# Six small changes around the engine waits of a four-layer graph network kernel

## The chip, the cores and the metric

The kernel runs on one NeuronCore of one Trainium2 chip. The metric is the device time of one execution in microseconds. An execution is also profiled; its instruction trace gives the rows below. TensorE multiplies, VectorE (DVE), ScalarE (ACT) and GpSimd (POOL) do element-wise work, and the SyncE queue (SP) issues the transfers.

## The reference

Input x has shape (64, 128, 128): 64 batches, 128 nodes, 128 features, fp32. Four graph layers follow one another, each with a residual and a layer norm:

```python
x = _layernorm(x + _L0_gnn_ref(x, adj, ...))   # two graph convolutions, then four LSTMs
x = _layernorm(x + _L1_gnn_ref(x, adj, ...))   # A_hat x, two dense layers with batch norm
x = _layernorm(x + _L2_gnn_ref(x, ..., adj, src, dst))   # edge attention over 256 edges
x = _layernorm(x + _L3_gnn_ref(x, adj, adj, W1, W2, W3)) # three convolutions with adj*adj
```

Layer 0 computes relu(adj (x Wg0 + b)) and the same again with Wg1, and then, for p = 1 to 4, the last state of an LSTM over windows of p nodes. Layer 1 is a batch norm of x W1 + b1 over all rows, ReLU, times W2, and a second batch norm. Layer 3 is two products with ReLU and one without.

## The kernel before, in words

The 64 batches are 16 groups of 4, so a tile of one group is 128 partitions by 512 columns. Where precision asks for it an fp32 operand is split in a high and a low part in fp32r and multiplied in three products (`mm3`, lines 108 to 112); elsewhere one fp32 product is used, which stands as two records in the trace. Every engine's order of work is written out by hand; semaphores tie the engines together.

**Front block** (`front`, from line 253). In slot i (line 670) TensorE does, each for the group that is so far: the adjT product of hw (line 677), the gate products of the p = 1 cell (`from_x`), h times Wg1, xw times adjT, and at last the input product with Wg0 of group i (`mm_each`, line 118, all in bank 0). VectorE casts a chunk of weights (lines 519 and 520) before it adds the bias of a group (line 351), and does the sorting of the edges between. The SyncE queue loads the inputs xts through two buffers (line 817): group i + 2 after the product of group i, and weights between. Then come the cells of p = 2 to 4 (line 576 for VectorE, 706 for TensorE): gates by three products each, ScalarE's sigmoids and tanhs (line 759), VectorE's cell and state (`state`, line 526), GpSimd's low parts of the result (line 368).

**First dense layer** (`l1_first`, line 891) starts inside the last windows of the LSTM. For each group GpSimd adds the parts of H (`total`), TensorE transposes them (`turn`, line 934), VectorE adds them to X (`add`, 991) and takes the statistics (`count`, 996 and 878), GpSimd takes the root (`roots`), VectorE forms -mean times rstd (`shift`, 1003), ScalarE normalises (`norm_a`, 969, four instructions) or, for the groups that are not in `ON_ACT` (11, 13, 15), VectorE does (1019). Then TensorE multiplies by ahat (118), ScalarE copies (963), TensorE multiplies by W1 (956), ScalarE adds the bias (984), VectorE takes statistics (1010). PREPARED and SHIFT (line 574) say after which cell of the last window the first four groups are counted and shifted. The logarithm of the edge weights (987) stands in slot 12. `coefs` forms the batch norm's scale and shift, and `keep_busy` gives TensorE five dummy products.

**Second dense layer** (`l1_second`, 1054) is a block of its own: ScalarE's ReLU (1079), TensorE's product (1117), VectorE's bias and statistics (1095, 1091), and in the third group an early square root (1083), which loads the table for line 1085. A block begins when all engines have ended the one before.

**Layers 2 and 3** (`l2_l3`, `l3`). Layer 3 works through ORDER (1549) in each slot; stage (3, k) is the W2 product in four parts, (4, 0) the W3 product (`product`, s == 4), (5, 0) a transpose, LAST the product with the squared adjacency and the residual, NEXT the norm of an earlier group into `res` and out.

Of the kernel before, what the change touches and what calls it, by code (L numbers as in the profile page):

```python
# [30 lines left out]
GB = 4  # L31
# [106 lines left out]
def build(nc, x, xt, adj, gnn_w, lstm_w, whole_w, late_w, vecs, bg0, bg1, src, dst, out):  # L138
    with ExitStack() as ctx:
# [33 lines left out]
        with nc.sbuf_tensor("H", [128, 2, NG, T, GB], F32R, side="right") as m.H:  # L173
            at1 = -(-nc.sbuf_base // 32) * 32
            m.pre1 = pre1.enter_context(nc.sbuf_tensor("pre1", [128, 2, B, T], F32))
            front(nc, m, at0, at1, x, xt, adj, gnn_w, lstm_w, whole_w, late_w, vecs, bg0, bg1, src, dst)
        with nc.sbuf_tensor("pre2", [128, B, T], F32, side="right") as m.pre2:
            with pre1:
                l1_second(nc, m)
            l2_l3(nc, m, out)  # L180
# [71 lines left out]
def front(nc, m, at0, at1, x, xt, adj, gnn_w, lstm_w, whole_w, late_w, vecs, bg0, bg1, src, dst):  # L252


    with ExitStack() as ctx:
# [8 lines left out]
        def early(name, shape, dt=F32, over=0):  # L264
# [14 lines left out]
        hs = sb("hs", [128, 2, 2, 512], F32R)  # L279
        perm = sb("perm", [128, ET, E])  # L280
# [35 lines left out]
            "xw", "h", "hw", "H_hi", "H_lo", "w_hi", "w_lo", "lbias")]  # L316
        made, dv, pe_s, rooted, chained = sem("su_made"), sem("su_dv"), sem("su_pe"), sem("su_root"), sem("su_chain")
# [6 lines left out]
        l1 = l1_first(nc, m, ctx, at2, cells, gate_act, h_hi, H_done)  # L324
        END = SKIPS, cells.turns(SKIPS) - 1
# [8 lines left out]
        SETUP_BANK = 5  # L334
        SLOTS = NG + 4
# [18 lines left out]
        with nc.Block() as block:  # L354
            @block.gpsimd
            def _(pool):
# [75 lines left out]
            def _(v):  # L432
# [109 lines left out]

                for i in range(SLOTS):
# [22 lines left out]
                    if live(i, 0):  # L566
                        v.wait_ge(prod[0], i + 1)
                        if i == 0:
                            v.wait_ge(bias_in, 32)

                        wait(v, prod[1], i)
                        with_bias(xw, ps[:, 0, :], bg0b).then_inc(xw_ready, 1)

                PREPARED, SHIFT = {(0, 1): 0, (1, 0): 1, (2, 0): 2, (3, 0): 3}, {(1, 0): 0, (1, 1): 1, (2, 1): 2}
                summed, last = 0, None
                for c in later_cells:
# [3 lines left out]
                    if last and c.tanh_at < 2:  # L580
# [4 lines left out]
                        if here == (1, 0):  # L585
                            l1.add(v, 1)

# [21 lines left out]
                    last = c  # L609
                state(last)  # L610
# [3 lines left out]
                l1.coefs(v)  # L614

            @block.tensor
            def _(pe):
# [51 lines left out]

                for i in range(SLOTS):  # L670
# [73 lines left out]
                keep_busy(nc, m, 7, 5)  # L744

            @block.scalar
            def _(act):
# [46 lines left out]
                for k in range(1, l1.SLOTS):  # L794
                    l1.scalar(act, k)

# [94 lines left out]
def l1_first(nc, m, ctx, at, cells, gate_act, h_hi, H_done):  # L891
# [5 lines left out]
    def sem(name):  # L897
# [7 lines left out]
    power = sb("c_power", [128, GB])  # L905
    st1 = sb("c_st1", [128, 2, NG, 6])
# [6 lines left out]
    summed, turned, added, counted, gathered, guarded, ready, shifted, normed_a, normed_v = [sem(f"c1_{n}") for n in (  # L913
        "summed", "turned", "added", "counted", "gathered", "guarded", "ready", "shifted", "normed_a", "normed_v")]
# [6 lines left out]
    ON_ACT = tuple(range(11)) + (12, 14)  # L921
# [15 lines left out]
    def tensor(pe, k):  # L937
        if k < NG:
# [3 lines left out]
            else:  # L942
                pe.wait_ge(normed_v, k + 1 - on_act)
# [28 lines left out]
    def scalar(act, k):  # L972
# [33 lines left out]
    def vector(v, k):  # L1006
# [5 lines left out]
        if g < NG:  # L1012
# [13 lines left out]
    def coefs(v):  # L1026
        v.wait_ge(judged, 2 * NG)
        batch_coef(nc, v, root, Chain(v, chs), [st1[:, t, :, :].rearrange("p g s -> p (g s)") for t in range(2)],
                   m.vec[:, V_G1:V_G1 + 2], m.vec[:, V_BE1:V_BE1 + 2], m.bn1[:, 0, :], m.bn1[:, 1, :], mv1, tmp, spread)

# [12 lines left out]

    def root_of(pool):
# [5 lines left out]
    r.begin, r.total, r.roots, r.root_of = begin, total, roots, root_of  # L1050
# [3 lines left out]
def l1_second(nc, m):  # L1054

    with ExitStack() as ctx:
        def sb(name, shape, dt=F32):
            return ctx.enter_context(nc.sbuf_tensor(name, shape, dt))

        def sem(name):  # L1060
            return ctx.enter_context(nc.semaphore(name))

        st2 = sb("c_st2", [128, NG, 6])
        tmp = sb("c_tmp2", [128, 8])
        pre1 = m.pre1[:, :, :, :].rearrange("p k (g b) t -> p k g (b t)", b=GB)
        pre2 = m.pre2[:, :, :].rearrange("p (g b) t -> p g (b t)", b=GB)
        ps = m.ps

        hid = sb("c_hid", [128, 2, 2, GN])
        relu, prod, kept2, counted2, rec2, root2, chs2, early_root = [sem(f"c2_{n}") for n in (  # L1070
            "relu", "prod", "kept", "counted", "rec", "root", "chain", "early")]
        with nc.Block() as block:
            @block.scalar
            def _(act):
                for i in range(NG):

                    wait(act, prod, i - 1)
                    for t in range(2):
                        nc.scalar.activation(hid[:, i % 2, t, :], pre1[:, t, i, :], ACT.Relu, bias=m.bn1[:, 1, t:t + 1],
                                             scale=m.bn1[:, 0, t:t + 1]).then_inc(relu, 1)  # L1080
# [3 lines left out]
                act.wait_ge(rec2, 1)  # L1084
                nc.scalar.activation(tmp[:, 4:5], tmp[:, 3:4], ACT.Sqrt).then_inc(root2, 1)

            @block.vector
            def _(v):
                def count(g):
                    v.wait_ge(kept2, g + 1)  # L1090
                    nc.vector.bn_stats(st2[:, g, :], pre2[:, g, :]).then_inc(counted2, 1)

                for g in range(NG):
                    v.wait_ge(prod, g + 1)
                    nc.vector.tensor_scalar(pre2[:, g, :], ps[:, g % 2, :], m.vec[:, V_B2:V_B2 + 1],
                                            None, ALU.add).then_inc(kept2, 1)
                    if g:
                        count(g - 1)
                count(NG - 1)
                v.wait_ge(counted2, NG)  # L1100
                chain = Chain(v, chs2)
# [634 lines left out]
```

## Time and profile before

| What | Value |
|---|---|
| median of 3 runs | 793.62 us (793.55 to 793.71) |
| profiled execution, device time | 793.36 us |
| its span, first to last instruction | 791.6 us |
| TensorE busy | 746.7 us (94%), granted clock 0.993 |
| VectorE busy | 574.8 us (73%) |
| ScalarE busy | 474.8 us (60%) |
| GpSimd busy | 207.8 us (26%) |
| moved by DMA | 17.37 MB |

The device time lies 1.76 us above the span. TensorE's busy time counts an instruction from its start to its modelled end, so neighbours overlap and 94% doesn't mean that it works at its peak. The stages by time from the span's start: front with p = 1 to about 105 us, the longer windows to about 319, first dense layer to 377, second to 413, layer 2 to about 560, layer 3 to the end.

### The profile page before, as it was taken

Reading aid. Unit: us, or ns where it says so; the run is one execution under the profiler, and the core shown is the slowest. Engines: PE = TensorE matmul, PEld = TensorE weight load, DVE = VectorE, ACT = ScalarE, POOL = GpSimd, SP = SyncE. Lnnn points to the kernel's source line nnn. Section 1 sums busy time; section 2 is a strip of 40 time slices with the busy share of each in tenths; the row PEclk is TensorE's granted clock in tenths of the full one; section 3 lists DMA queues with packets and bytes.
Section 4 is the critical chain, followed back from the end, with each engine's and each line's share of the span. In section 5 each row is a group of like instructions: output and inputs, shape, how many; then the busy total and the mean of one; then the engine's idle time right before and its main releaser. Section 6 shows DMA issues by size and latency. Waiting matters only on the chain. (4 is left out here: it accounts for less than half of the span.)

```text
span 791.6 us, 12008 instructions
## 1 busy us (share of the span) xinstructions
PE 746.7 (94%) x4361; PEld 621.7 (79%) x4361; DVE 574.8 (73%) x1447; ACT 474.8 (60%) x847; POOL 207.8 (26%) x259
## 2 busy tenths in 40 slices
PE   6999999999999999998996998999899999999994
PEld 6899978899998887664344887889788888888883
DVE  3899867767777788997577788699555656665655
ACT  1666677666775657787766776256655444444442
POOL 3344422221110052771002686133200101010100
PEclk9999999999999999999999999999999999999998
DMA  5222080000000000000000000000000000101001
GB/s 167 84 66 59 14 235 9 0 1 1 1 1 1 0 1 1 1 0 1 0 1 0 1 2 2 1 1 2 1 1 14 14 27 14 27 14 28 14 27 40
DMA packets 16778, 17.37 MB, mean 22 GB/s; under 512 B 1616, under 2 KB 11472, under 8 KB 16720
## 3 DMA queue, kind: packets, MB, share of 16 engines
q1 hardware_dynamic: 16720, 16.61, 7.2%
q8 instruction: 35, 0.57, 0.3%
q14 instruction: 23, 0.19, 0.1%
HBM read 12.41 MB, written 4.19 MB: 21 GB/s over the span
## 5 line engine op out<-in xcount | busy, mean ns | idle before, releaser
L759 ACT ACTIVATE gates<-ps,lbias 128x512 f32<-128x512 f32 (+1 forms) x252 | 147.6, 636 | 14.6 <-PE ps L112 11.2
L368 POOL TENSOR_TENSOR H<-hf,H 128x512 fp32r<-128x512 f32 (+1 forms) x36 | 50.1, 1391 | 177.8 <-DVE H L538 177.8
L110 PE MATMUL ps<-H,lstm 128*128 128x512 f32 (+1 forms) x252 | 94.3, 374 | 0.5 <-ACT gates L759 0.5
L112 PE MATMUL ps<-H,lstm 128*128 128x512 f32 (+1 forms) x252 | 92.7, 368 | 0.0
L111 PE MATMUL ps<-H,lstm 128*128 128x512 f32 (+1 forms) x252 | 92.6, 368 | 0.0
L750 ACT ACTIVATE tanc<-cell 128x512 f32<-128x512 f32 (+1 forms) x72 | 41.9, 582 | 68.0 <-DVE cell L601 56.7
L532 DVE TENSOR_TENSOR hf<-gates,tanc 128x512 f32<-128x512 f32 (+1 forms) x72 | 47.7, 663 | 38.5 <-ACT tanc L750 28.5
L124 ACT ACTIVATE f_h<-ps 128x512 fp32r<-128x512 f32 x64 | 38.3, 598 | 58.7 <-PE ps L112 58.7
L130 DVE SCALAR_TENSOR_TENSOR f_h<-ps,f_h 128x512 fp32r<-128x512 f32 x64 | 44.3, 692 | 33.0 <-ACT f_h L124 33.0
L110 PE MATMUL ps<-hs,lstm 128*128 128x512 f32 (+1 forms) x144 | 52.0, 361 | 2.5 <-DVE hs L541 2.5
L886 POOL TENSOR_SCALAR f_mv<-f_mv 128x4 f32<-128x4 f32 x15 | 3.4, 229 | 190.9 <-DVE f_mv L878 190.9
L110 PEld LDWEIGHTS ps<-H,lstm 128*128 128x128 f32 x252 | 47.5, 189 | 7.6 <-POOL H L368 0.9
L112 PEld LDWEIGHTS ps<-H,lstm 128*128 128x128 f32 x252 | 47.5, 188 | 7.7
L110 PE MATMUL ps<-f_a,late 128*128 128x512 f32 x128 | 52.4, 410 | 0.5 <-DVE f_a L131 0.5
L111 PEld LDWEIGHTS ps<-H,lstm 128*128 128x128 f32 x252 | 47.5, 189 | 6.7
L112 PE MATMUL ps<-hs,lstm 128*128 128x512 f32 (+1 forms) x144 | 51.4, 357 | 0.0
L111 PE MATMUL ps<-hs,lstm 128*128 128x512 f32 (+1 forms) x144 | 51.4, 357 | 0.0
L112 PE MATMUL ps<-f_a,late 128*128 128x512 f32 x128 | 50.4, 394 | 0.0
L111 PE MATMUL ps<-f_a,late 128*128 128x512 f32 x128 | 50.2, 392 | 0.0
L131 DVE TENSOR_TENSOR f_ax<-ps,f_ax 128x512 fp32r<-128x512 f32 x16 | 11.1, 692 | 34.4 <-ACT f_ax L124 34.4
L118 PEld LDWEIGHTS ps<-gnn,gates 128*128 128x128 f32 x256 | 32.3, 197 | 4.3 <-DVE gates L351 3.0
L118 PE MATMUL ps<-gnn,gates 128*128 128x128 f32 x256 | 33.0, 282 | 2.5 <-DVE gates L351 2.5
(249 smaller groups left out, 1992.9 us busy)
## 6 DMA issues: line engine op xcount, KB each, us to landing
fc<-in_xt SPq DMA_DIRECT2D x16, 256.0 KB, 2.7
out<-f_res SPq DMA_DIRECT2D x32, 128.0 KB, 1.9
lraw<-in_lstm_w SPq DMA_DIRECT2D x8, 256.0 KB, 3.0
late_raw<-in_late_w SPq DMA_DIRECT2D x8, 96.0 KB, 3.2
whole<-in_whole_w SPq DMA_DIRECT2D x1, 576.0 KB, 3.5
gnn<-in_gnn_w SPq DMA_DIRECT2D x1, 192.0 KB, 2.5
row_i<-in_src SPq DMA_DIRECT2D x1, 128.0 KB, 3.1
bg0b<-in_bg SPq DMA_DIRECT2D x1, 64.0 KB, 3.1
```

Of the source, the lines that this page charges most:

```text
L110: nc.tensor.matmul(out, wh, xh, start=start, stop=False)
L111: nc.tensor.matmul(out, wh, xl, start=False, stop=False)
L112: return nc.tensor.matmul(out, wl, xh, start=False, stop=stop)
L118: last = nc.tensor.matmul(o, x, w, start=True, stop=True)
L124: return nc.scalar.activation(out, psum, func)
L130: return nc.vector.scalar_tensor_tensor(out=out, in0=psum, scalar=0.0, in1=f32(hi), op0=ALU.max, op1=ALU.subtract)
L131: return nc.vector.tensor_tensor(out, psum, f32(hi), ALU.subtract)
L368: nc.gpsimd.tensor_tensor(lo_, cols(c, hf[:, c.q, 0:c.n]), f32(hi_), ALU.subtract).then_inc(H_done, 1)
L532: vec.tensor_tensor(hf[:, q, 0:c.n], gates[:, q, 3, 0:c.n], tanc[:, q, 0:c.n], ALU.mult).then_inc(h_raw, 1)
L750: nc.scalar.activation(tanc[:, c.q, 0:c.n], cell[:, c.q, 0:c.n], ACT.Tanh).then_inc(tanh_done, 1)
L759: nc.scalar.activation(gates[:, c.q, g, 0:c.n], ps[:, 4 * c.q + g, 0:c.n], ACT.Tanh if g == 2 else ACT.Sigmoid, bias=m.lbias[:, col:col + ...
L886: nc.gpsimd.tensor_scalar(var, var, EPS_NORM, None, ALU.add).then_inc(guarded, 1)
```

## The change

It has these parts.

- Start: VectorE clears a tile `warm` first; TensorE makes two dummy products of it, and then the input products of groups 0 and 1, group 1's in bank 4, before slot 0. The others stay where they were.
- Last windows: the count of group 1 moves from behind cell (1, 0) to behind the state that follows it. The add of group 4 moves from slot 0 of the first dense layer to before the last state.
- Norms: group 11 goes to ScalarE; groups 13 and 15 to GpSimd (`norm_p`), with two passes each.
- The logarithm moves behind the last bias pass, with a square root after it.
- The second dense layer becomes part of the front block. Its tiles lie where they are free, and its early square root goes. ScalarE waits there for the coefficients.
- Layer 3: the W3 product waits for the parts of its input one by one. For the last group the transpose is copied back as fp32 and multiplied by `adj2` in one fp32 product, with no low part; in the last slots VectorE does NEXT before LAST.

```diff
@@ front @@
+        warm = nc.alloc_sbuf_tensor_at("warm", [128, 512], F32, offset=at2)
+        dense2 = l1_second(nc, m, ctx, at2, l1)
+        XW_BANK = (0, 4) + (0,) * (NG - 2)
...
                 for g in range(l1.AHEAD, NG):
                     l1.roots(pool, g)
+                    if g in l1.ON_POOL:
+                        l1.norm_p(pool, g)
...
+                vec.memset(warm[:, :], 0.0).then_inc(warmed, 1)
...
-                PREPARED, SHIFT = {(0, 1): 0, (1, 0): 1, (2, 0): 2, (3, 0): 3}, {(1, 0): 0, (1, 1): 1, (2, 1): 2}
+                PREPARED, SHIFT = {(0, 1): 0, (2, 0): 2, (3, 0): 3}, {(1, 0): 0, (1, 1): 1, (2, 1): 2}
...
+                        if here == (1, 1):
+                            l1.count(v, 1)
...
+                l1.add(v, l1.AHEAD)
                 state(last)
...
                 l1.coefs(v)
+                dense2.vector(v)
...
+                def x_product(i):
+                    pe.wait_ge(landed[i % 2], 16 * (i // 2 + 1))
+
+                    wait(pe, xw_ready, i if i > 1 else 0)
+                    mm_each(nc, ps[:, XW_BANK[i], :], xts[:, i % 2, :], w0).then_inc(prod[0], 1)
+
+                pe.wait_ge(warmed, 1)
+                for _ in range(2):
+                    nc.tensor.matmul(ps[:, 7, :], warm[:, 0:128], warm[:, :], start=True, stop=True)
+                pe.wait_ge(gnn_in, 16)
+                x_product(0)
+                x_product(1)
                 for i in range(SLOTS):
...
-                    if live(i, 0):
-                        if i == 0:
-                            pe.wait_ge(gnn_in, 16)
-                        pe.wait_ge(landed[i % 2], 16 * (i // 2 + 1))
-
-                        wait(pe, xw_ready, i)
-                        mm_each(nc, ps[:, 0, :], xts[:, i % 2, :], w0).then_inc(prod[0], 1)
+                    if live(i, 0) and i > 1:
+                        x_product(i)
...
                 keep_busy(nc, m, 7, 5)
+                dense2.tensor(pe)
...
+                dense2.scalar(act)
@@ l1_first @@
-    ON_ACT = tuple(range(11)) + (12, 14)
+    ON_POOL = (13, 15)
+    ON_ACT = tuple(g for g in range(NG) if g not in ON_POOL)
...
-        if k == NG - 4:
+        if k == NG:
             nc.scalar.activation(m.loga[:, :], m.loga[:, :], ACT.Ln, bias=m.eps_log[:, 0:1]).then_inc(logged, 1)
+            nc.scalar.activation(early[:, :], m.eps_log[:, :], ACT.Sqrt).then_inc(early_root, 1)
...
-        n = k + 2
-        if ON_ACT[-2] - 1 <= n < NG and n not in ON_ACT:
-            v.wait_ge(ready, n + 1)
-            for b, x in enumerate(group4(X[:, n, :])):
-                b += n * GB
-                last = nc.vector.tensor_scalar(x, x, mv[:, b, 0:1], mv[:, b, 1:2], ALU.subtract, ALU.mult)
-            last.then_inc(normed_v, 1)
...
+    def norm_p(pool, g):
+
+        x = X[:, g, :].rearrange("p (b d) -> p b d", b=GB)
+        mean, rstd = [mv[:, g * GB:(g + 1) * GB, k].unsqueeze(2).broadcast_to([128, GB, D]) for k in range(2)]
+        n = ON_POOL.index(g) + 1
+        pool.wait_ge(gathered, g + 1)
+        nc.gpsimd.tensor_tensor(x, x, mean, ALU.subtract).then_inc(centred, 1)
+        pool.wait_ge(centred, n)
+        pool.wait_ge(ready, g + 1)
+        nc.gpsimd.tensor_tensor(x, x, rstd, ALU.mult).then_inc(normed_p, 1)
@@ l1_second @@
-        with nc.Block() as block:
...
-                    if i == 2:
-
-                        nc.scalar.activation(tmp[:, 6:7], m.eps_log[:, :], ACT.Sqrt).then_inc(early_root, 1)
...
+    def scalar(act):
+        act.wait_ge(first.chs, first.scaled_at)
@@ l3 @@
         elif s == 4:
             for t in range(4):
+                pe.wait_ge(lo[3], count(3, max(t, 1), g))
...
             if what == LAST:
-                if live(i, 2):
+                if i == NG + 1:
+                    pe.wait_ge(hi[5], NG)
+                    nc.tensor.matmul(ps[:, LAST_BANK, :], m.adj2[:, :], t3[:, :], start=True,
+                                     stop=True).then_inc(last_prod, 1)
+                elif live(i, 2):
...
-            elif k == 0:
+            elif k == 0 and s != 4:
...
-            if WHOLE_F32[s]:
+            if (s, i - BEHIND[s]) == (5, NG - 1):
+                nc.scalar.activation(t3[:, :], ps[:, BANK[s][k], :], func).then_inc(hi[s], 1)
+            elif WHOLE_F32[s]:
...
-        for what in ORDER:
+        for what in ORDER if i <= NG else (NEXT, LAST):
```

## Rows read from the trace of the kernel before

**Rows 1.** The page's groups: line, engine, operation | busy, mean ns | idle before.

```profile
L110 PE MATMUL ps<-H,lstm 128*128 128x512 f32 (+1 forms) x252 | 94.3, 374 | 0.5 <-ACT gates L759 0.5
...
L110 PEld LDWEIGHTS ps<-H,lstm 128*128 128x128 f32 x252 | 47.5, 189 | 7.6 <-POOL H L368 0.9
```

**Rows 2.** Timeline of the start: start us, duration, engine, line, operation, idle before.

```profile
8.73 2.08 PE L118 MATMUL ps<-gnn,gates 128*128 128x128 f32 x8 [2.54 <-DVE gates L351]
...
10.61 1.91 PE L118 MATMUL ps<-gnn,fc 128*128 128x128 f32 x8
...
12.31 2.18 PE L118 MATMUL ps<-gnn,gates 128*128 128x128 f32 x16
...
15.22 1.06 PE L677 MATMUL ps<-gnn,gates 128*128 128x128 f32 x8
```

**Rows 3.** Timeline of VectorE, ScalarE and TensorE, 294 to 299 us.

```profile
295.43 0.87 DVE L996 BATCH_NORM_STATS2 c_stats<-X 128x6 f32<-128x128 f32 x4
...
295.55 0.63 ACT L750 ACTIVATE tanc<-cell 128x512 f32<-128x512 f32 x1 [3.91 <-DVE cell L601]
...
296.63 0.13 DVE L1003 SCALAR_TENSOR_TENSOR c_below<-c_mv 128x4 f32<-128x4 f32 x1
...
298.61 0.50 PE L110 MATMUL ps<-hs,lstm 128*128 128x512 f32 x1 [1.00 <-DVE hs L541]
```

**Rows 4.** Timeline of ScalarE, one round of the first dense layer.

```profile
336.08 0.60 ACT L963 ACTIVATE c_agg<-ps 128x512 f32<-128x512 f32 x1
...
336.56 1.66 ACT L969 ACTIVATE X<-X,c_below,c_mv 128x128 f32<-128x128 f32 x4
...
338.09 1.27 ACT L984 ACTIVATE pre<-ps,vec 128x512 f32<-128x512 f32 x2
...
339.23 0.61 ACT L963 ACTIVATE c_agg<-ps 128x512 f32<-128x512 f32 x1
```

**Rows 5.** Timeline, 353 to 376 us, and the GpSimd pass of line 1204.

```profile
353.91 1.85 DVE L1019 TENSOR_SCALAR X<-X,c_mv 128x128 f32<-128x128 f32 x4
...
369.33 1.98 PE L956 MATMUL ps<-c_agg,whole 128*128 128x512 f32 x4 [2.29 <-ACT c_agg L963]
...
372.04 3.60 PE L956 MATMUL ps<-c_agg,whole 128*128 128x512 f32 x8
...
L1204 POOL TENSOR_TENSOR X<-X,d_mv x13: 1037/1043/1045, 426.4 to 486.5; 128x512 f32<-128x512 f32 x13
```

**Rows 6.** Timeline, coefficients and the second dense layer's begin.

```profile
379.56 0.16 DVE L871 TENSOR_TENSOR bn<-vec,c_tmp 128x2 f32<-128x2 f32 x1
380.25 2.93 ACT L1079 ACTIVATE c_hid<-pre,bn 128x512 f32<-128x512 f32 x4 [3.88 <-PEq L354]
...
384.67 1.28 ACT L1083 ACT_TABLE_LOAD   x1
...
387.02 4.53 PE L1117 MATMUL ps<-c_hid,whole 128*128 128x512 f32 x10 [0.49 <-ACT c_hid L1079]
```

**Rows 7.** Timeline of the last group's chain.

```profile
777.91 0.50 PE L110 MATMUL ps<-f_h,f_w 128*128 128x512 f32 x1 [1.41 <-DVE f_h L130]
...
782.99 0.69 DVE L131 TENSOR_TENSOR f_s<-ps,f_s 128x512 fp32r<-128x512 f32 x1 [4.11 <-ACT f_s L124]
...
785.06 0.69 DVE L839 TENSOR_TENSOR X<-ps,X 128x512 f32<-128x512 f32 x1 [1.38 <-PE ps L112]
...
786.99 1.09 DVE L1667 TENSOR_SCALAR f_res<-X,f_mv 128x128 f32<-128x128 f32 x4
787.11 0.30 ACT L1649 ACTIVATE f_mv<-f_mv,f_guard 128x4 f32<-128x4 f32 x1 [2.63 <-DVE f_mv L878]
```

**Rows 8.** Timeline of VectorE, 323 to 326 us.

```profile
323.40 0.69 DVE L532 TENSOR_TENSOR hf<-gates,tanc 128x512 f32<-128x512 f32 x1 [0.70 <-ACT tanc L750]
...
325.50 0.68 DVE L991 TENSOR_TENSOR X<-ps,X 128x512 f32<-128x512 f32 x1
```

**Rows 9.** Windows: length, busy us per engine, granted clock, DMA share, GB/s.

```profile
434.00:438.00 4.00, 2.46 (x13) 2.25 (x14) 3.35 (x12) 2.71 (x5) 1.60 (x3) 0.75 0.00 0
```

More of the change, by code:

```diff
@@ L175, in build @@
             m.pre1 = pre1.enter_context(nc.sbuf_tensor("pre1", [128, 2, B, T], F32))
+            m.pre2, = over_pre2(nc, [("pre2_early", [128, B, T], F32)])
             front(nc, m, at0, at1, x, xt, adj, gnn_w, lstm_w, whole_w, late_w, vecs, bg0, bg1, src, dst)
-        with nc.sbuf_tensor("pre2", [128, B, T], F32, side="right") as m.pre2:
-            with pre1:
-                l1_second(nc, m)
+        with nc.sbuf_tensor("pre2", [128, B, T], F32, side="right"):
+            pre1.close()
             l2_l3(nc, m, out)
@@ L912, in l1_first @@
     ps = m.ps
-    summed, turned, added, counted, gathered, guarded, ready, shifted, normed_a, normed_v = [sem(f"c1_{n}") for n in (
-        "summed", "turned", "added", "counted", "gathered", "guarded", "ready", "shifted", "normed_a", "normed_v")]
+    summed, turned, added, counted, gathered, guarded, ready, shifted, normed_a, centred, normed_p = [sem(f"c1_{n}") for n in (
+        "summed", "turned", "added", "counted", "gathered", "guarded", "ready", "shifted", "normed_a", "centred", "normed_p")]
     agged, copied, wide, kept, judged, spread, root, chs, made, logged = [sem(f"c1_{n}") for n in (
@@ L1027, in coefs @@
         v.wait_ge(judged, 2 * NG)
-        batch_coef(nc, v, root, Chain(v, chs), [st1[:, t, :, :].rearrange("p g s -> p (g s)") for t in range(2)],
+        chain = Chain(v, chs)
+        batch_coef(nc, v, root, chain, [st1[:, t, :, :].rearrange("p g s -> p (g s)") for t in range(2)],
                    m.vec[:, V_G1:V_G1 + 2], m.vec[:, V_BE1:V_BE1 + 2], m.bn1[:, 0, :], m.bn1[:, 1, :], mv1, tmp, spread)
+        r.scaled_at = chain.n
     def begin(pool):
@@ L1049, in l1_first @@
     r.add, r.count, r.shift, r.vector, r.coefs = add, count, shift, vector, coefs
-    r.begin, r.total, r.roots, r.root_of = begin, total, roots, root_of
-    return r
[L1054 to L1071, printed above, removed]
-        with nc.Block() as block:
[L1073 to L1080, printed above, removed]
-                    if i == 2:
-                        nc.scalar.activation(tmp[:, 6:7], m.eps_log[:, :], ACT.Sqrt).then_inc(early_root, 1)
[L1084 to L1101, printed above, removed]
-                chain(nc.vector.bn_aggr(tmp[:, 0:2], st2[:, :, :].rearrange("p g s -> p (g s)")))
-                chain(nc.vector.tensor_scalar(tmp[:, 2:3], tmp[:, 1:2], EPS_NORM, None, ALU.add))
-                nc.vector.reciprocal(tmp[:, 3:4], tmp[:, 2:3]).then_inc(rec2, 1)
-                v.wait_ge(root2, 1)
-                chain(nc.vector.tensor_tensor(m.bn2[:, 0:1], m.vec[:, V_G2:V_G2 + 1], tmp[:, 4:5], ALU.mult))
-                chain(nc.vector.tensor_tensor(tmp[:, 5:6], tmp[:, 0:1], m.bn2[:, 0:1], ALU.mult))
-                chain(nc.vector.tensor_tensor(m.bn2[:, 1:2], m.vec[:, V_BE2:V_BE2 + 1], tmp[:, 5:6], ALU.subtract))
-            @block.tensor
-            def _(pe):
-                for i in range(NG):
-                    wait(pe, kept2, i - 1)
-                    for t in range(2):
-                        pe.wait_ge(relu, 2 * i + t + 1)
-                        last = nc.tensor.matmul(ps[:, i % 2, :], whole(m, "L1W2", t), hid[:, i % 2, t, :], start=t == 0,
-                                                stop=t == 1)
-                    last.then_inc(prod, 1)
-                keep_busy(nc, m, 7, 5)
@@ L1563, in bank, with product @@
         return ps[:, FIRST_BANK if (s, g) == (0, 0) else BANK[s][k], :]
-    def product(s, k, g):
+    def product(pe, s, k, g):
         o = bank(s, k, g)
@@ L1594, in first_product @@
         pe.wait_ge(m.normed, 1)
-        product(0, 0, 0).then_inc(prod[0], 1)
+        product(pe, 0, 0, 0).then_inc(prod[0], 1)
     def first_hi(act):
@@ L1630, in tensor @@
                 pe.wait_ge(out_read, NG)
-            product(s, k, g).then_inc(prod[s], 1)
+            product(pe, s, k, g).then_inc(prod[s], 1)
     def scalar(act, i):
```

61 lines of the change are left out of this document (58 added, 3 removed).

## The prediction

> **What bounds the kernel now.** I read the groups of the page first, then the waits of TensorE, then the timeline of each stretch where TensorE waits. Through the recurrent layer TensorE is the bound: the 252 first-of-three products of the H inputs had 0.5 us of idle time before them in all [rows 1]. So what is saved ahead of that layer comes out at its end, and what is saved on another engine inside it is worth nothing unless TensorE waits for it. Outside it there are six places.
>
> At the start [rows 2], TensorE idles 2.54 us for VectorE's bias (it sits behind the first weight casts), then does the adjacency product of group 0 and the input product of group 1. Both run at half rate: eight records take 1.91 to 2.08 us, spaced 0.21, where eight such take 1.06 from 15.22 on, spaced 0.11. That is what the lower of the clock's two levels (1.2 and 2.4 GHz) gives, though the page's granted clock reads full there. The level rises soon after 12.31: the sixteen records from there take 2.18.
>
> In the last windows of the recurrent layer TensorE waits once, 1.00 us, for a state [rows 3]. In the first dense layer VectorE and ScalarE are both full: ScalarE's copy, four normalisations and two bias passes follow one another with no idle time, one round each 3.15 us [rows 4]; TensorE's own round is 3.09 by my count (eight records at 0.11, four transposes at 0.12, four wide records at 0.43). Late in that layer the round breaks twice: VectorE puts in the normalisation of groups 11, 13 and 15, and ScalarE's table load and logarithm leave TensorE idle 2.29 us [rows 5]. Then come the pause for the batch coefficients, the second dense layer with a table load in it [rows 6], and the last group's chain, where everything is latency [rows 7].
>
> **The change, part by part.**
>
> *Start.* The bias of group 0 still waits for the casts, so group 0's adjacency product stays at 8.73. Group 1's input product (10.61 to 12.31) goes into the 2.54 us before it. The order then is: adjacency product, ReLU (0.60, as any 128x512 copy [rows 4]), product with Wg1. Two dummy fp32 products from about 1.3 us keep TensorE at work until it does real products; they take four records of twice 0.43 at the low level [rows 5], 3.4 us, and end near 4.8, when group 0's input may already be there. Such a delay is covered, as VectorE's bias of group 0 ends only at 8.7. If the clock has risen by 8.73, the adjacency product ends 0.89 + 0.17 later, at 9.8; the ReLU starts there (now 10.8, where the product ends) and Wg1's product at 10.45 (now 12.31). Two groups of products (0.89 each) and the input product of group 2 follow without a wait; the first L677 starts near 13.1 to 13.2, not 15.22: 2.0 us. If the clock rises only where it does now, 8.73 to 10.8 stays, Wg1 starts at 11.5, and 0.5 is left. I take 2.0: ahead of 8.73 TensorE will have worked from 1.3 to about 7, where in the run shown it had idled from the start to its first input and again for 2.54. Moved with it: the SyncE queue may load group 3's input some 3 us sooner; it waits for nothing new. The memset is in VectorE's idle first microsecond.
>
> *Count behind the state.* The statistics of group 1 begin at 295.43 and, with their four aggregates, end at 296.63; tanh had ended at 296.18 [rows 3]. Behind the state they give it 0.44 us, all TensorE's: 1.00 becomes 0.56. What is late next: GpSimd's root of group 1 starts 2.6 us later and VectorE's shift may wait a few tenths for it; the following states are needed more than 1 us after they are ready, so I count nothing. Bounds 0 and 0.44.
>
> *Add of group 4 ahead of the last state.* VectorE idles 0.70 there for tanh [rows 8] and the add takes 0.68, so some 0.62 is won and carried through the full rounds: TensorE's and ScalarE's rounds are no longer than VectorE's. Bounds 0 and 0.7.
>
> *Late norms and logarithm.* Three norms leave VectorE. Group 11 goes to ScalarE, which was idle there (its round was without a norm), 13 and 15 to GpSimd: two passes of 1.04 each per group [rows 5] behind its root. The add of group 13 ended at 353.91; with 0.62 less it ends at 353.3, and that of group 15 two rounds later, at 359.6. Its count takes 1.25 (as group 1's [rows 3]), the shift 0.2: ScalarE's norm of group 14 starts at 361.05. Then norm 1.53, two bias passes 1.14, copy 0.60: 364.35. TensorE: four wide records 1.72, product of group 15 0.89: the wide records of group 14 start at 367.0 instead of 372.04. From there to the last statistics nothing is changed. So this stretch gives 5.0 us, the 0.62 included. GpSimd: group 15 is counted at 360.85, its root takes 1.35 (an estimate: a pass of 1.04 and a short add), the norm 2.1: ready at 364.4, wanted at 366.1; group 13 has as much to spare.
> VectorE's one pass over group 11 took 1.85 with GpSimd at work beside it, where four of the same form took 1.09 [rows 5, 7]. The Trainium skill, SBUF — State Buffer, "Who interferes with whom", says that a VectorE instruction with two SBUF inputs, or a tensor_scalar in its two-port mode, and a GpSimd one block each other for the whole instruction. By that rule, with which 1.85 against 1.09 agrees, each norm on GpSimd could hold a shift for 1.04, and at worst the sum below would be 9.6. By the order of the work I count nothing: the shifts fall outside the two norms, and 361.05 for the one that matters lies before the second.
>
> *Pause.* ScalarE is idle for 3.88 before 380.25, so free at 376.37, and the coefficients end at 379.72, 3.35 later [rows 6]. Load 1.28, logarithm 0.51, load 1.28, square root 0.1 before the next can start: 3.17 (0.51 and 0.1 are estimates: 0.60 is what twice the columns take [rows 4]). Hidden, with 0.18 to spare; the cover is the coefficient chain. Cost 0, at worst 0.3.
> The Trainium skill, ScalarE: Activation LUTs, "What ACT_TABLE_LOAD costs", gives 1.28 us and a drain of 1.38 for each switch. By that figure the pause would be 2.6 us longer and the sum 9.1; the trace has the 1.28, and rival 3 weighs the drain.
>
> *One block.* Between coefficients and the first ReLU of the second layer lie 0.53 us (379.72 to 380.25); a semaphore takes some 0.06: 0.47. TensorE's filler ends before, as it starts 5 us sooner. The load of 1.28 with its square root at 384.67 goes; TensorE waited 0.49 for it at 387.02 and lost some 0.2 more around it: 0.7 (bounds 0.5 and 0.8).
>
> *The end* [rows 7]. The last W3 product waits 1.41 us for the fourth part's low half. With a wait per part it follows the W2 product at once: 1.57 (0.16 is the overlap of two records). The low half of the last transpose (0.69, and 0.03 to start it) goes: 0.72. Then VectorE waits 1.38 for three products at a falling clock; one fp32 product of two wide records needs 0.43 + 0.59 and the semaphores 0.09: 0.27. Group 14's output pass (1.09) moves ahead, so the reciprocal waits only for the square root that ends at 787.41, not 787.98: 0.53. Sum 3.1, bounds 2.5 and 3.3. In the 15 other groups the wait per part is met long before.
>
> **Sum.** 2.0 + 0.44 + 5.04 + 0.47 + 0.7 + 3.09 = 11.7. The profiled execution took 793.36 (span 791.6), so 781.6; the median of the runs is 0.26 above it: 781.9.
>
> **The rivals.**
> 1. *GpSimd's norms come late.* For: little slack (1.6). Against: few VectorE instructions with two SBUF inputs are left there. Beyond 1.6 us each microsecond is TensorE's; I estimate half of the layer's gain gone, 2.5: 784.4. Chance 0.12.
> 2. *The clock.* In the four microseconds from 434 TensorE's granted clock was 0.75, half of them at the lower level [rows 9], after a stretch in which it worked with gaps. Events now come at other moments: the fall can vanish (1.7 less, 780.2), come twice (783.6), or the dummy products not raise the clock at the start (783.4). Chance 0.15.
> 3. *Table loads drain.* By the page's rule named above: where ScalarE has to empty before and after each load, the pause grows. In the trace the load at 384.67 lets the next ReLU end before 387.02, when TensorE goes on [rows 6]: 2.35 for load, square root and ReLU (0.8), which leaves no room for 1.38. Place: the pause, 2.6 us, 784.5. Chance 0.03.
> 4. *Slower: the waits in the W3 product stop the weight loads from running ahead.* Sixteen groups with three more waits, 48 in all; from 0.245 us each they eat the whole 11.7. A weight load that no longer hides costs 0.19 [rows 1] and the restart of the stream some 0.1 (an estimate), so 0.29 times 48 is 13.9: 793.62 - 11.7 + 13.9 = 795.8. Against: in the recurrent layer each three products have a wait too, and idle time is 0.5 in 252 [rows 1]. Chance 0.02.
> 5. *Nothing arrives*: the lead of the start is eaten by a later transfer, or the late norms were hidden. TensorE's 2.29 us wait speaks against it. 786 to 790. Chance 0.02.
>
> The forecast has 0.66. Adding up bounds: 0.5 to 2.3 at the start, 3 to 5.7 in the first layer, 0.8 to 1.3 around the second, 2.5 to 3.3 at the end, the clock 1.7 either way. All bad ends at once give 787, all good ones 779; I take 779.0 to 785.8, which takes in rivals 1 to 3. The measurement tells 0.2% (1.6 us) from no change: faster 0.97, same 0.01, slower 0.02.
>
> **What would show it.** The first L677 near 13.2 with all L118 products after 8.7 spaced 0.11; one wait of some 0.56 at the last state; wide products of group 14 about 7.5 us sooner than 372.04 (the leads of start and state included); ScalarE hardly idle between the square root and the first ReLU of the second layer; the last output pass at about 776.5. Wrong would be: TensorE waiting for GpSimd's X, ScalarE late at the first ReLU, or idle time before the W3 products.

## The result, and the profile after

The kernel after takes 781.29 us in the median of four executions (780.95 to 783.01), the kernel before 793.66 beside it: a ratio of 0.985, 95% interval 0.983 to 0.986. The forecast was 781.9. The profiled executions differ by 12.41 us (793.36 and 780.95), where the sum of the terms had 11.7. By the moments at which the same work of TensorE starts in both traces:

| stretch | forecast | measured |
|---|---|---|
| start, to the first adjT product of hw (L677 before, L700 after) | 2.0 | 1.85 |
| count behind the state | 0.44 | 0.36 |
| rest of the recurrent and first dense layers | 5.04 | 5.04 |
| one block | 0.47 | 0.48 |
| second dense layer | 0.7 | 0.73 |
| second graph layer with the attention | 0 | 0.84 |
| the last group | 3.09 | 3.11 |

The timeline of the kernel after, start (start us, duration, engine, line, operation, count, idle before), against [rows 2]:

```profile
1.50 3.78 PE L689 MATMUL ps<-warm 128*128 128x512 f32 x4 [1.50 <-DVE warm L549]
5.08 2.79 PE L118 MATMUL ps<-gnn,fc 128*128 128x128 f32 x16
8.75 1.16 PE L118 MATMUL ps<-gnn,gates 128*128 128x128 f32 x8 [0.88 <-DVE gates L355]
10.59 2.05 PE L118 MATMUL ps<-gnn,gates 128*128 128x128 f32 x16 [0.69 <-ACT gates L799]
...
13.37 1.06 PE L700 MATMUL ps<-gnn,gates 128*128 128x128 f32 x8
```

The adjacency product still starts at 8.7, but takes 1.16 instead of 2.08: the clock is up, and so is its follower's. The missing 0.15: a product behind a wait takes 1.16 to its end and not the 1.06 of one in a full stream, so the ReLU starts at 9.94 and not at 9.8.

The one wait at a state, against [rows 3], and the add of group 4 (320.40) in VectorE's gap ahead of the last state, against [rows 8]:

```profile
294.41 0.69 DVE L538 TENSOR_TENSOR hf<-gates,tanc 128x512 f32<-128x512 f32 x1 [0.63 <-ACT tanc L769]
...
296.21 0.86 DVE L1020 BATCH_NORM_STATS2 c_stats<-X 128x6 f32<-128x128 f32 x4
...
296.35 0.50 PE L110 MATMUL ps<-hs,lstm 128*128 128x512 f32 x1 [0.29 <-DVE hs L547]
...
320.40 0.68 DVE L1015 TENSOR_TENSOR X<-ps,X 128x512 f32<-128x512 f32 x1
```

The wait is 0.29, 0.71 less than the 1.00 of before, though only 0.36 of it arrives at the layer's end: TensorE had lost 0.27 of its lead before it reached the wait (1.85 at the start, 1.58 at the first hs product of this cell at 293.15). Late in the first dense layer, against [rows 5], GpSimd does its two passes of 1.04 (L1069, L1072; four in all) and TensorE's wide products of group 14 come at 364.79, 7.25 sooner:

```profile
353.85 1.04 POOL L1069 TENSOR_TENSOR X<-X,c_mv 128x512 f32<-128x512 f32 x1
354.97 1.04 POOL L1072 TENSOR_TENSOR X<-X,c_mv 128x512 f32<-128x512 f32 x1
...
362.08 1.98 PE L979 MATMUL ps<-c_agg,whole 128*128 128x512 f32 x4 [0.47 <-ACT c_agg L986]
...
364.79 3.60 PE L979 MATMUL ps<-c_agg,whole 128*128 128x512 f32 x8
```

The pause, against [rows 6]:

```profile
369.13 1.28 ACT L1010 ACT_TABLE_LOAD   x1
370.43 0.51 ACT L1010 ACTIVATE loga<-loga,eps_log 128x256 f32<-128x256 f32 x1
370.95 1.28 ACT L1011 ACT_TABLE_LOAD   x1
372.25 0.20 ACT L1011 ACTIVATE c_early<-eps_log 128x1 f32<-128x1 f32 x1
372.32 0.16 DVE L891 TENSOR_TENSOR bn<-vec,c_tmp 128x2 f32<-128x2 f32 x1
372.51 3.70 ACT L1107 ACTIVATE c_hid<-pre,bn 128x512 f32<-128x512 f32 x5
```

Both loads, logarithm and square root follow one another within 0.02 us and are done (372.45) before the coefficients (372.48): covered with 0.03 to spare. The last group, against [rows 7]:

```profile
770.04 0.60 ACT L1674 ACTIVATE f_t<-ps 128x512 f32<-128x512 f32 x1 [2.20 <-PE ps L112]
770.69 0.66 PE L1617 MATMUL ps<-ident,f_t 128*128 128x128 f32 x4 [0.69 <-ACT f_t L1674]
771.38 0.60 ACT L1672 ACTIVATE f_t<-ps 128x512 f32<-128x512 f32 x1 [0.75 <-PE ps L1617]
772.03 1.12 PE L1640 MATMUL ps<-f_t,adj 128*128 128x512 f32 x2 [0.69 <-ACT f_t L1672]
773.20 0.69 DVE L859 TENSOR_TENSOR X<-ps,X 128x512 f32<-128x512 f32 x1 [2.58 <-PE ps L1640]
...
775.24 0.30 ACT L1682 ACTIVATE f_mv<-f_mv,f_guard 128x4 f32<-128x4 f32 x1 [1.75 <-DVE f_mv L898]
775.57 0.18 DVE L1694 RECIPROCAL f_mv<-f_mv 128x4 f32<-128x4 f32 x1 [0.36 <-ACT f_mv L1682]
775.79 1.12 DVE L1700 TENSOR_SCALAR f_res<-X,f_mv 128x128 f32<-128x128 f32 x4
```

No low half stands between transpose and last product, and no output pass between statistics and reciprocal. The last pass starts at 775.79.

The clock in the second graph layer. A window of the kernel before (length, busy us of PE, PEld, DVE, ACT, POOL, then granted clock, DMA share, GB/s), and under it one of the kernel after:

```profile
436.00:440.00 4.00, 3.91 (x24) 3.54 (x24) 2.22 (x10) 1.69 (x5) 3.32 (x4) 0.57 0.00 0
```

After:

```profile
413.00:417.00 4.00, 3.85 (x12) 2.04 (x9) 2.02 (x10) 1.55 (x4) 0.78 (x1) 0.57 0.00 0
```

Each kernel has one fall of 3.41 us to the lower level in the second graph layer, but at another piece of work: before behind group 6's residual branch (ScalarE's pass into `d_z`, with which this layer begins for each group), after behind group 3's.

### The profile page after: what moved, and what is told of

It reads as the page before. It is cut to its first block and busy times, and to the rows that moved or that the text cites. A ratio compares the mean times of both kernels' runs of the same rounds, so it can differ in the third digit from the quotient of the medians.

```text
span 779.2 us, 12001 instructions
## 1 busy us (share of the span) xinstructions
PE 747.8 (96%) x4364; PEld 621.0 (80%) x4364; DVE 572.1 (73%) x1436; ACT 477.0 (61%) x851; POOL 212.3 (27%) x263
## 3 DMA queue, kind: packets, MB, share of 16 engines
HBM read 12.41 MB, written 4.19 MB: 21 GB/s over the span
```

## The experiments

All start from the kernel after. The milestones named are read in each trace against the kernel after (its one profiled execution); what a kernel loses in a stretch is the difference of two milestones, so that a late input or a clock fall elsewhere doesn't enter. The ratios are to the kernel before on the same chip. Their intervals reach 1 to 3 us to either side, and only that of experiment 1 is clear of the kernel after's (12 lies at its edge). So the prices below are readings of one trace each. Numbers in parentheses further down are those of the experiments; code is shown in part, with ... where it is cut.

**1. The start as before.** The dummies are gone, and:

```
-        XW_BANK = (0, 4) + (0,) * (NG - 2)
+        XW_BANK = (0,) * NG
...
-                x_product(0)
-                x_product(1)
...
-                    if live(i, 0) and i > 1:
+                    if live(i, 0):
```

> The kernel after with the start of before: the input products of groups 0 and 1 in their old slots, no dummy products. Theory (every microsecond won ahead of the recurrent layer is carried to the end): the first adjacency product of group 0's second graph layer at 15.2 again instead of 13.37, all later points 1.85 us later than in the kernel after, about 783.1 in all, or up to 0.5 us to either side of that if the fall of the clock in the second graph layer lands elsewhere. Rival (the lead of the start is eaten by a later wait): 781.3.

Ratio 0.988 (0.987 to 0.990), 784.98 us. The first adjT product of hw (L695 here) comes at 16.31, 2.93 later than after, not 1.85. TensorE's timeline of this kernel:

```profile
9.10 2.08 PE L118 MATMUL ps<-gnn,gates 128*128 128x128 f32 x8 [2.90 <-DVE gates L355]
10.97 1.91 PE L118 MATMUL ps<-gnn,fc 128*128 128x128 f32 x8
12.68 2.90 PE L118 MATMUL ps<-gnn,gates 128*128 128x128 f32 x16
```

The transfer that VectorE waits for (`late_raw`) came 0.36 late, and the sixteen records took 2.90 instead of the 2.18 of [rows 2]: the clock rose later beside the same work. The lead stays 2.88 to the end of the first dense layer, so a lead at the start is carried; its size is 1.9 to 2.9 by these two pairs, by the moment of the rise. Two falls in the second graph layer in place of one add 1.37, which makes the 4.25 of the whole.

**2. No dummy products.**

```
-                for _ in range(2):
-                    nc.tensor.matmul(ps[:, 7, :], warm[:, 0:128], warm[:, :], start=True, stop=True)
```

> The kernel after without the two dummy products ahead of the first input; the input products of groups 0 and 1 stay together. Theory (the dummies are what has the clock up by the adjacency product at 8.75): that product and the first product with the second weight run with their records 0.21 apart, the first adjacency product of the second graph layer comes at 14.0 to 14.7 instead of 13.37, and the whole is 0.6 to 1.3 us longer, about 782.3. Rival (the two input products, back to back, raise the clock as early without them): 13.4 and 781.3.

Ratio 0.986 (0.983 to 0.989). The first adjT product of hw comes 0.96 later, at 14.33; the adjacency product starts at 8.79 (after: 8.75) and takes 2.08. So the dummies are worth 0.96 here, and by difference the moved input product the rest.

**3. Two more fillers in the second graph layer.**

```
-                            keep_busy(nc, m, 7, 1)
+                            keep_busy(nc, m, 7, 3 if i == 1 else 1)
```

> The kernel after with two more filler products in the 2.35 us in which TensorE waits at 409.6 to 411.9. Theory (the clock falls at 413.01 because TensorE had stood still in waits before it, and the fall costs 0.72 us between the residual branch of group 3 and that of group 4): no fall in this stretch, the branch of group 4 0.7 us sooner, 780.6 in all; the fillers end at 411.3, ahead of the transposes of group 2. Rival (the fall only moves to a later moment, as it did from 436 to 413 between the two kernels): 780.8 to 781.8.

780.41 us, ratio 0.983 (0.981 to 0.984). The fillers leave 0.64 of the wait of 2.35, and the granted clock is full in all three windows of this kernel from 409:

```profile
409.00:413.00 4.00, 3.36 (x12) 1.52 (x11) 3.58 (x19) 3.20 (x5) 0.54 (x2) 1.00 0.00 0
413.00:417.00 4.00, 2.12 (x11) 1.07 (x9) 2.73 (x12) 2.31 (x6) 1.11 (x3) 1.00 0.00 0
417.00:421.00 4.00, 3.13 (x24) 2.72 (x24) 2.23 (x8) 3.10 (x6) 2.94 (x3) 1.00 0.00 0
```

Group 4's branch comes 0.71 sooner, and nothing is given back. The next fall comes at the end, behind TensorE's last product.

**4. All norms on ScalarE.**

```
-    ON_POOL = (13, 15)
+    ON_POOL = ()
```

> The kernel after with the normalisations of groups 13 and 15 on ScalarE, as the others, and none on GpSimd. Theory (rounds 12 and 13 are short, 2.71 and 3.43 us, because ScalarE has no normalisation of 1.53 in them): round 12 goes back to 3.15, and the normalisation of group 15 pushes the bias passes ahead of the wide products of group 14: these 0.4 to 1.8 us later than 364.79, 782.3 in all. Rival (GpSimd's passes hold VectorE's statistics as long as they save): no change or 0.3 us shorter, 781.0 to 781.3.

Ratio 0.986 (0.985 to 0.988). The wide products of group 14 lose 0.67 within the layer, and the last statistics 0.1 more: within the expectation. GpSimd's share in the gain is 0.7 to 0.8.

**5. The norms of 11, 13 and 15 on VectorE.** Four `tensor_scalar` passes of each group ahead of the count of group k + 4, as before.

> The kernel after with the normalisations of groups 11, 13 and 15 on VectorE again, as before; the logarithm stays in the pause. Theory (in the kernel before, the rounds with such a pass were longer: the one of group 11 took 4.71 instead of 3.16): 1.5 us for group 11 and 1.0 to 1.8 for groups 13 and 15 together; the wide products of group 14 2.5 to 3.3 us later than 364.79, about 784.2 in all. Rival (the logarithm alone had made the late rounds long, and the passes were hidden): under 1 us, 781.3 to 782.3.

Ratio 0.987 (0.985 to 0.989). 2.49 within the layer: 1.55 in the round that has the pass of group 11 (4.72 us, where the kernel after has 3.17), the rest with 13 and 15. Most of the norms' gain is that they left VectorE; where they go is worth 0.8 of it. VectorE's pass over group 11 took 1.86, those over 13 and 15 1.11 and 1.10: half of the 1.55 is that the first of these stood beside GpSimd's sum (1.26, from 351.60), as in the kernel before, where one of its four instructions took 1.09 and the median of all twelve is 0.34.

**6. The logarithm in round 12.**

```
+        if k == NG - 4:
+            nc.scalar.activation(m.loga[:, :], m.loga[:, :], ACT.Ln, bias=m.eps_log[:, 0:1]).then_inc(logged, 1)
         if k == NG:
-            nc.scalar.activation(m.loga[:, :], m.loga[:, :], ACT.Ln, bias=m.eps_log[:, 0:1]).then_inc(logged, 1)
```

> The kernel after with the logarithm and its table load back in round 12 of the first dense layer, and only the early square root in the pause. Theory (ScalarE is full there): its 1.28 + 0.51 us go to the end of the layer, the wide products of group 14 1.3 to 1.8 us later than 364.79, and the pause gives nothing back, as the coefficients set its end: 782.8 in all. Rival (GpSimd's normalisations have made ScalarE idle enough late in the layer): 0 to 0.5, 781.5.

Ratio 0.988 (0.985 to 0.992). Inside the layer it lost 3.51, twice the expectation. TensorE's timeline of this kernel:

```profile
367.73 3.36 PE L979 MATMUL ps<-c_agg,whole 128*128 128x512 f32 x4 [2.29 <-ACT c_agg L986]
370.89 1.40 PE L118 MATMUL ps<-ahat,X 128*128 128x128 f32 x8
372.12 3.60 PE L979 MATMUL ps<-c_agg,whole 128*128 128x512 f32 x8
```

The wait of 2.29 is exactly that of [rows 5] and lengthens round 13 by 1.82 (5.25 against 3.43). Behind it the four wide records took 3.36 instead of 1.98: the granted clock in the window from 368 to 372 is 0.57, and round 14 is 1.68 longer. In the kernel before the same wait was followed by no fall. So the term is 1.82, and 3.5 where the clock joins in.

**7. Count ahead of the state, add in its round.**

```
-                PREPARED, SHIFT = {(0, 1): 0, (2, 0): 2, (3, 0): 3}, ...
+                PREPARED, SHIFT = {(0, 1): 0, (1, 0): 1, (2, 0): 2, (3, 0): 3}, ...
...
-                        if here == (1, 1):
-                            l1.count(v, 1)
...
-                l1.add(v, l1.AHEAD)
                 state(last)
...
-        if r.AHEAD < g < NG:
+        if r.AHEAD <= g < NG:
```

> The kernel after with the statistics of group 1 ahead of the state again, and the add of group 4 in its round instead of ahead of the last state: two stages, read apart. Theory: the last product of a state comes 0.36 us later (that is what the two profiles differ by beside the start), and from there to the wide products of group 14 another 0.6 to 0.7 are lost, carried by full rounds: 782.3 in all. Rivals: the count costs the 0.71 by which the one wait became shorter; the add is worth nothing, because TensorE's rounds of 3.09 are the bound of the layer's middle: 781.7.

Ratio 0.987 (0.984 to 0.990). From the first product of the recurrent layer to its last state product it takes 299.41 us, the kernel after 298.99, all others of this list 298.90 to 298.95: the count is worth 0.42 to 0.51, not the 0.71 of the wait. The wait itself is 1.00 here as before, 0.29 to 0.31 in four of the other twelve traces that count behind the state (the kernel after's among them), and 0.53 to 0.54 in eight; in these four TensorE came to it later. The add is worth 0.74. The start is the surprise, in TensorE's timeline of this kernel and in a window of it:

```profile
1.51 3.78 PE L686 MATMUL ps<-warm 128*128 128x512 f32 x4 [1.51 <-DVE warm L549]
5.08 1.81 PE L118 MATMUL ps<-gnn,fc 128*128 128x128 f32 x8
7.49 1.16 PE L118 MATMUL ps<-gnn,fc 128*128 128x128 f32 x8 [0.59 <-DMA fc<-in_xt]
9.62 1.68 PE L118 MATMUL ps<-gnn,gates 128*128 128x128 f32 x8 [0.97 <-DVE gates L355]
11.99 3.78 PE L118 MATMUL ps<-gnn,gates 128*128 128x128 f32 x16 [0.69 <-ACT gates L796]
```

The window:

```profile
10.00:14.00 4.00, 3.31 (x16) 3.02 (x16) 1.66 (x4) 0.60 (x1) 3.69 (x15) 0.51 0.57 168
```

The start's code is that of the kernel after. Its transfers came later, TensorE waited 0.59, 0.97 and 0.69, and the clock that the dummies had raised fell back; the first adjT product of hw (L697) came at 17.10, 3.72 late, of which 0.87 are the transfers' and 2.85 the clock's. The trace of 6 shows the same (17.26). These waits don't explain the fall: in the trace of 5 they are the same, and the clock stayed up.

```profile
7.58 1.16 PE L118 MATMUL ps<-gnn,fc 128*128 128x128 f32 x8 [0.58 <-DMA fc<-in_xt]
9.72 1.16 PE L118 MATMUL ps<-gnn,gates 128*128 128x128 f32 x8 [0.99 <-DVE gates L355]
11.57 2.05 PE L118 MATMUL ps<-gnn,gates 128*128 128x128 f32 x16 [0.69 <-ACT gates L799]
```

It stayed up in 11 too, with 1.29, 0.99 and 0.69. The executions of 6 took 784.80, 784.84, 788.43 and 790.44 us, those of 7 783.00, 784.09, 786.87 and 787.01; of each the slowest is the one profiled.

**8. One wait for W3, statistics first.**

```
-                pe.wait_ge(lo[3], count(3, max(t, 1), g))
...
-            elif k == 0 and s != 4:
+            elif k == 0:
...
-        for what in ORDER if i <= NG else (NEXT, LAST):
+        for what in ORDER if i <= NG else (LAST, NEXT):
```

> The kernel after with one wait ahead of all twelve records of the W3 product, as before, in all 16 groups, and with the last statistics ahead of the output pass of group 14 on VectorE again. Theory: nothing in the first 15 groups; the first W3 product of the last group 1.57 us later than in the kernel after, and the last output pass another 0.53 later, together 2.1: 783.4. Rival (48 waits keep weight loads from running ahead, so that their loss eats part of the gain): the 15 other groups get shorter without them, by 0.3 us or more in the 199.1 from the first W3 product to that of the last group.

Ratio 0.986 (0.984 to 0.989). Each of the first 15 groups begins its W3 product 0.24 later than in the kernel after, the first (568.18) as the fifteenth (757.27): the waits cost these groups nothing. The last group's begins 1.80 later, so 1.56 are lost there. From there to the end 0.65 more: 0.10 up to the copy of the W3 product (3.10 against 3.00, as a product behind a wait starts its stream more slowly), and 0.55 from the last sum to the end (4.25 against 3.70).

**9. Logarithm and square root in the second dense layer.**

```
-        if k == NG:
-            nc.scalar.activation(m.loga[:, :], m.loga[:, :], ACT.Ln, bias=m.eps_log[:, 0:1]).then_inc(logged, 1)
-            nc.scalar.activation(early[:, :], m.eps_log[:, :], ACT.Sqrt).then_inc(early_root, 1)
...
+            if i == 2:
+                nc.scalar.activation(m.loga[:, :], m.loga[:, :], ACT.Ln, bias=m.eps_log[:, 0:1]).then_inc(first.logged, 1)
+                nc.scalar.activation(tmp[:, 6:7], m.eps_log[:, :], ACT.Sqrt).then_inc(first.early_root, 1)
```

> The kernel after with logarithm and early square root taken out of the pause and put behind the ReLU passes of group 2 of the second dense layer: two table loads in a stretch in which TensorE lives from ScalarE's passes (3.17 us more work there: 1.28 + 0.51 + 1.28 + 0.1). One load with its square root, 1.48 us, had cost TensorE 0.7 in the kernel before, so 0.8 of such work is hidden. Theory (a table load costs its 1.28 and nothing beside it): 2.3 to 2.6 us later at the end of the second dense layer, and the pause unchanged, as the coefficients set its end: 783.8 in all. Rival (ScalarE empties before and after each load, 1.38 us for each by the Trainium skill, ScalarE: Activation LUTs, "What ACT_TABLE_LOAD costs"; this sentence alone rests on the page): 5.0 to 5.4 later, 786.5.

Ratio 0.989 (0.985 to 0.992). The layer ends 2.55 later, and ScalarE shows why:

```profile
377.29 1.28 ACT L1108 ACT_TABLE_LOAD   x1
378.59 0.51 ACT L1108 ACTIVATE loga<-loga,eps_log 128x256 f32<-128x256 f32 x1
379.11 1.28 ACT L1109 ACT_TABLE_LOAD   x1
380.41 0.20 ACT L1109 ACTIVATE c_tmp<-eps_log 128x1 f32<-128x1 f32 x1
380.51 4.46 ACT L1105 ACTIVATE c_hid<-pre,bn 128x512 f32<-128x512 f32 x6
```

From the end of the ReLU (377.28) to the next are 3.22 us: two loads, two short passes and nothing else. The drain of 1.38 that the Trainium skill names (ScalarE: Activation LUTs, "What ACT_TABLE_LOAD costs") isn't in this trace, ahead of a load or behind it.

**10. The second dense layer in its own block.** Its three engines' parts stand in a second `nc.Block()`.

> The kernel after with the second dense layer in a block of its own again, everything else as it is (logarithm and early square root stay ahead of it). Theory (0.53 us lay between the coefficients and the first ReLU in the kernel before, and 0.06 in the kernel after): the first ReLU of the second dense layer 0.4 to 0.5 us later behind the coefficients, and TensorE's fillers the same; 781.8. Rival (ScalarE's logarithm and square root set the start and not the block): no change, 781.3.

Ratio 0.986 (0.982 to 0.989). 0.49 between the last statistics and the first ReLU, as expected.

**11. The last low half back.** Low half, three products, the order of after.

> The kernel after with the low half of the last group's last transpose and its three products in place of one fp32 product; order and waits stay as they are. Theory: the low half gives 0.72 and the product 0.27 less, so the last sum starts 0.99 us later behind the transpose, and the end is 1.0 later: 782.3. Rival (one fp32 product of two records costs as much as three products, the clock being full there): 0.7, 782.0.

Ratio 0.986 (0.983 to 0.989). From the start of the last W3 product the end is only 0.57 later, less than either:

```profile
772.98 0.60 ACT L124 ACTIVATE f_s<-ps 128x512 fp32r<-128x512 f32 x1 [0.75 <-PE ps L1617]
...
773.61 0.69 DVE L131 TENSOR_TENSOR f_s<-ps,f_s 128x512 fp32r<-128x512 f32 x1 [1.40 <-ACT f_s L124]
774.36 0.50 PE L110 MATMUL ps<-f_s,adj2s 128*128 128x512 f32 x1 [1.41 <-DVE f_s L131]
...
775.36 0.69 DVE L859 TENSOR_TENSOR X<-ps,X 128x512 f32<-128x512 f32 x1 [1.06 <-PE ps L112]
```

At a full clock three products take 1.00 from start to the add, the one fp32 product of the kernel after 1.17. The low half does cost 0.73; the fp32 product gives 0.17 of it back. In the kernel before the three took 1.32, as the clock fell among them.

**12. A version that goes on.** Experiment 3, and VectorE's bias of group 0 ahead of the first weight casts:

```
+                    if i == 0:
+                        bias_in_slot(0)
                     if live(i, 0):
                         cast_weights(i)
...
-                    if live(i, 0):
+                    if live(i, 0) and i > 0:
+                        bias_in_slot(i)
```

> The kernel after with two more filler products in the second graph layer, as in fill_layer2, and with VectorE's bias of group 0 ahead of the first weight casts instead of behind them. Theory (the adjacency product of group 0 waits for the load of the late weights through those casts, 0.88 us here and more where the load lands later): it starts near 7.3 instead of 8.75, the first adjacency product of the second graph layer near 12.0 to 12.4, and the clock doesn't fall back before it; with the 0.75 of the fillers 2.0 us shorter than the kernel after, 779.2 in all. Rival (another transfer, of the bias or of the input of group 2, is late next): 0.75 us, 780.5.

779.27 us, ratio 0.980 (0.978 to 0.983). TensorE's timeline of this kernel:

```profile
6.84 1.16 PE L118 MATMUL ps<-gnn,fc 128*128 128x128 f32 x8 [0.24 <-DMA fc<-in_xt]
7.84 1.06 PE L118 MATMUL ps<-gnn,gates 128*128 128x128 f32 x8
9.58 2.05 PE L118 MATMUL ps<-gnn,gates 128*128 128x128 f32 x16 [0.69 <-ACT gates L804]
```

The adjacency product starts 0.91 sooner, not 1.4: VectorE's bias is ready at 7.33, but group 1's input product stands ahead on TensorE and waits 0.24 for its transfer. 1.05 of the start and 0.72 of the fillers arrive, 1.77 in all. What is left to wait for is 0.24 and 0.69, where the kernel after had 0.88 and 0.69.

## Why the forecast came out

*Start, 2.0.* Measured 1.85, by the mechanism named: the clock was up at 8.75. The dummies' part is 0.96 (2). But the term is no constant. It is 2.93 beside experiment 1. Of the ten profiled executions that have exactly this start, eight have the first adjT product of hw at 13.36 to 14.47, by the landing of the transfers; that the kernel after's is 13.37, near the best of them, is in part luck. In two (6, 7) the clock fell back, which cost 2.85. The rival "the clock" had the dummies that don't raise it, at 1.5; that they raise it and it falls again was not foreseen.

*Count, 0.44.* 0.36 between the two profiles, 0.42 to 0.51 in 7: the term was right. The 0.56 that I named for the wait is 0.29 in the kernel after, as TensorE came to it 0.27 later beside the kernel before; in eight other traces it is 0.53 to 0.54. Why TensorE's stream is that much slower in some executions is open.

*First layer, 5.04.* Measured 5.04. I had it as one sum along the way of group 14; the experiments split it: 2.49 for the norms, 1.82 for the logarithm, 0.74 for the add (the working had 0.62), 5.05 together. The 1.82 leaves out the 1.68 that the clock's fall added in 6, as the kernel before had the wait and no fall. Rival 1 (GpSimd late) had no room: with the norms on ScalarE the layer is 0.8 longer. No shift was held up by GpSimd's passes: VectorE's shifts stand at 352.35 and 358.59, outside them (353.85 to 356.01, 360.08 to 362.25), as forecast. What a shift beside one would cost, no run shows.

*Pause, 0, and one block, 0.47.* The margin was 0.03 and not 0.18, for the square root takes 0.20 and not 0.1, and some 0.05 lie between the four; it held. The block cost 0.49 in 10.

*Second dense layer, 0.7.* 0.73. Rival 3 (drain) is refuted by 9: 2.55 where it had 5.0 to 5.4.

*End, 3.09.* 3.11, but two terms were off and made up for each other, which is luck: the fp32 product gave 0.15 and not 0.27 (and would lose 0.17 at a full clock, 11), the earlier W3 product gave 1.57 at its start and 0.10 more in its stream (8). The low half, 0.73, and the order, 0.55, are near the 0.72 and 0.53 forecast. Rival 4 (waits in the W3 product) is refuted by 8.

*The step that failed* is the second graph layer at zero, worth 0.84. 0.56 of that is the clock: across the two falls the distance of the same work in both traces grows from 8.46 to 9.02. Against experiment 3, which has no fall, the fall of before costs 1.28 and that of after 0.71. The other 0.28 lie at one place in the trace of before, where VectorE stood idle 0.44 us with nothing named but the issue of its instruction; none of the other thirteen traces has this, and its cause is open:

```profile
529.51 0.69 DVE L1421 TENSOR_TENSOR e_av<-ps,attn 128x512 f32<-128x512 f32 x1 [0.44 <-issue]
```

Rival 2 had the fall vanish or come twice. Both occur, but neither in the kernel after; I hadn't priced the same fall at another piece of work. Over the profiles the price follows from where it falls, counted from the first residual branch (405.68 in the kernel after):

| fall starts behind the first branch | us lost |
|---|---|
| 6.4 (6), 6.7 (9) | 1.62, 1.35 |
| 7.1 (2), 7.2 (4), 7.3 (after), 7.6 (8) | 0.96, 0.88, 0.71, 0.50 |
| 12.3 (1), 12.5 (7) | 0.83, 0.63 |
| 21.6 to 23.8 (before, 1, 5, 6, 7, 9, 10, 11) | 1.2 to 1.3 |

Experiments 1, 6, 7 and 9 had two falls, 3 and 12 none. So the same code loses 0.5 to 2.9 us there, by the moment at which it arrives. Which moment makes TensorE's clock fall is not told by these rows. All twelve traces without the two fillers have one fall or two here, the two with them (3, 12) none; that filling the wait of 2.35 takes the fall away rests on these two.

## What to carry to other kernels

Add up a stretch along the chain of one late group, and check the sum by undoing one part at a time: here three parts gave 5.05 for a term of 5.04, once the clock's fall in one of them was taken out. Where a stretch has TensorE waiting, leave a few microseconds of the range to the clock, and look there for the next gain: two filler products in a wait of 2.35 us were worth 0.7, as much as a table load out of the second dense layer. A clock raised by dummies isn't safe behind them: with nearly the same waits it fell back in one trace (7) and held in another (5). Moving what makes TensorE wait (here a bias behind weight casts) gave 1.05 more in 12. And a start that depends on transfers has to be read from several traces: the same code gave 13.36 to 14.47 with the clock up.

## What was not expected of the hardware

A clock raised by dummy products fell back (7) where TensorE waited 0.59, 0.97 and 0.69; it stayed up with 0.58, 0.99 and 0.69 (5) and with 1.29, 0.99 and 0.69 (11). The fall cost 2.85. A VectorE pass of 0.34 took 1.09 beside a GpSimd sum (before, and again in 5). A fp32 product of 128x512 took 1.17 us from its start to its reader's, the three products of a split pair 1.00. A wait of 2.29 of TensorE was followed by a clock fall in one kernel (6) and by none in another (before), at the same work.
